# Stacked rows 12 partitions apart, and another global order of the steps, in an eight-core kernel of gated slot attention, causal attention and a mixture of experts

## The chip, the cores and the metric

The kernel runs on all eight cores of one Trainium2 chip. Each core takes four of the 32 sequences and all weights, and the cores don't speak to each other. The time is the device time of the slowest core in microseconds (us). Engines are named as the profile names them: PE is TensorE's matmul, PEld its weight load, DVE is VectorE, ACT is ScalarE, POOL is GpSimd and SP is SyncE, which here only issues DMAs.

## What is computed

For each sequence of 256 tokens by 128 channels, in float32:

```python
# gated slot attention: 8 heads, 16 key channels, 64 slots
q, k, v = silu(x @ Wq), silu(x @ Wk), x @ Wv
log_f = log_sigmoid(x @ Wf1 @ Wf2); s = 1 - exp(log_f)
hk = hk * exp(g_t) + k_t s_t ; ok_t = q_t hk      # a scan over the tokens
qv = softmax(ok)
hv = hv * exp(g_t) + s_t v_t ; ov_t = qv_t hv     # a second scan
x = layernorm(x + (rmsnorm(ov * sigmoid(x @ Wg1 @ Wg2)) * norm_w) @ Wo)
# pre-norm causal attention, 16 heads of 8 channels
x2 = x + softmax(causal(q2 k2 / sqrt(8))) v2 @ Wo2 + bo
# 8 experts of width 512, the best two by a gate, computed densely
out = layernorm(x + x2 + sum_e gate_e * (gelu(nx2 @ fc1_e + b1_e) @ fc2_e + b2_e))
```

## The kernel before

A core does three kinds of work for each of its four sequences. Part A (A0 to A3) is the gated slot attention, part B (B0 to B3) the causal attention, part M (M0 to M3) the eight experts. Each part is cut into steps. The list `SCHEDULE` gives one global order of all 428 steps, and each engine runs the pieces that it has in a step, in just this order (`in_order`). So the order decides what an engine that waits is holding up: whatever stands behind it in the list. SP follows the same list for the DMAs of the steps that have some, and POOL for its own pieces.

Steps of part A that matter here: `proj` and `gf` are the projections; `kt`, `pt0`, `pt1` make the masked products of keys and queries, with masks that POOL multiplies; `gp`, `y0`, `y1`, `dv`, `yt` make decays; `kty0` to `kty2` and `ht0` to `ht2` make the states (each a product on PE, then DVE); `ok0`, `ok1` the first scan's result (17 or 18 small products, then three operations on DVE); `softmax` an exponential on ACT, a product on POOL and a sum on DVE; `qet`, `r0`, `r1`, `ov0`, `ov1` the second scan; `og`, `ot`, `pr`, `x1` the norm, the output projection and the layer norm. `og` has a power on POOL between two pieces of DVE. A0, A2 and A3 use one set of buffers (the arena), A1 another that lies where the experts' weights come later, so those are loaded after `A1.x1`. A2.proj waits for A0.pr, A3.proj for A2.pr.

Steps of part B: `x1c` and `nht` are the layer norm; `pqk` the projection of queries and keys. The score products are made in bfloat16 of float32 values split into three parts. DVE writes the three parts (lines 1095 to 1101), and SP copies them into the stacked tensors `Qst` and `Kst` (lines 474 to 481): six pairs of parts, each for queries and for keys, so twelve DMAs of 64 KB per sequence. One DMA takes 128 partitions of 512 bytes and writes 8 partitions of 16 heads by 512 bytes. The stack has 96 rows (`KMAX`), of which 48 are filled; the rest is zero. `sc0` to `sc11` are the scores and their maxima (PE waits in `sc0` for all twelve DMAs; DVE makes a maximum for each, and PE is at most two ahead); `mt` stacks the maxima with one more DMA; `s0` to `s11` the scores again and their exponentials on ACT; `av`, `tr`, `at`, `pr2`, `nh2`, `lg`, `gate`, `gt` end the attention and make the gates. `B3.x1c` has POOL clear the buffers of B3 (`fill_attn(3)`, seven memsets).

Steps of part M: `up0` to `up15` (two products and two Gelus each), `b2`, `down0` to `down15` (four products, and an addition on DVE into the accumulator), `end0`, `end1` the final layer norm. M(i).up0 waits for the last addition of the sequence before. `W0.w0` to `W0.w3` are single products whose result nobody reads.

Of the kernel before, what the change touches and what calls it, by code (L numbers as in the profile page):

```python
# [62 lines left out]


SCHEDULE = """
A0.proj A1.proj A0.gf A0.kt A0.pt0 A1.gf A0.gp A1.kt A1.pt0 A1.gp A0.y0 A0.y1 W0.w0 A0.pt1 A1.y0 A1.y1 A1.pt1 A0.dv
A1.dv A0.yt0 A0.yt1 A1.yt0 A1.yt1 A0.kty0 A0.kty1 A0.kty2 A1.kty0 A0.ht0 A0.ht1 A1.kty1 A1.kty2 A0.ht2 A0.ok0 A1.ht0
A1.ht1 A1.ht2 A0.ok1 A1.ok0 A0.softmax0 A0.softmax1 A1.ok1 W0.w1 A0.qet0 A0.qet1 A0.r0 A1.softmax0 A0.r1 A1.softmax1
A1.qet0 A0.ov0 A0.ov1 A0.og A0.ot A0.pr A0.x1 A1.qet1 B0.x1c A2.proj A1.r0 A2.gf A1.r1 A1.ov0 B0.nht A2.kt A2.pt0
A1.ov1 A2.gp A1.og B0.pqk A2.y0 A2.y1 A2.pt1 A2.dv A2.yt0 A1.ot A2.yt1 A1.pr A2.kty0 A2.kty1 A2.kty2 A2.ht0 A2.ht1  # L70
A2.ht2 A1.x1 B0.sc0 B0.sc1 A2.ok0 B0.sc2 B0.sc3 A2.ok1 B0.sc4 B0.sc5 B0.sc6 B0.sc7 B0.sc8 B0.sc9 B0.sc10 A2.softmax0
A2.softmax1 A2.qet0 A2.qet1 B0.sc11 A2.r0 B0.mt A2.r1 A2.ov0 A2.ov1 B0.s0 A2.og B0.s1 B0.s2 B0.s3 B0.s4 B0.av0 B0.s5
B0.s6 W0.w2 B1.x1c B0.s7 A2.ot B0.s8 A2.pr B0.av1 B0.s9 B0.s10 B0.av2 A2.x1 B0.s11 A3.proj B0.av3 B0.tr0 B0.tr1 B0.at
A3.gf W0.w3 A3.kt B0.pr2 A3.pt0 B1.nht B0.nh2 A3.gp B0.lg M0.up0 M0.up1 A3.y0 A3.y1 A3.pt1 B1.pqk A3.dv A3.yt0 A3.yt1
B0.gate M0.up2 A3.kty0 A3.kty1 A3.kty2 M0.up3 M0.up4 A3.ht0 M0.up5 A3.ht1 A3.ht2 A3.ok0 A3.ok1 A3.softmax0 A3.softmax1
B0.gt M0.up6 M0.up7 B1.sc0 B1.sc1 A3.qet0 A3.qet1 B1.sc2 B1.sc3 M0.up8 B1.sc4 B1.sc5 M0.up9 B1.sc6 M0.up10 B1.sc7
M0.up11 B1.sc8 B1.sc9 A3.r0 B1.sc10 B1.sc11 A3.r1 M0.up12 M0.up13 A3.ov0 B1.mt M0.up14 M0.up15 A3.ov1 A3.og B1.s0
M0.b2 B1.s1 M0.down0 B1.s2 M0.down1 B1.s3 B1.s4 B1.av0 B1.s5 A3.ot B1.s6 M0.down2 B1.s7 A3.pr B1.s8 B2.x1c A3.x1
B1.av1 B1.s9 B1.s10 B1.av2 B1.s11 M0.down3 B1.av3 B2.nht M0.down4 B1.tr0 M0.down5 B1.tr1 B2.pqk B1.at M0.down6
M0.down7 B1.pr2 M0.down8 M0.down9 M0.down10 M0.down11 M0.down12 M0.down13 M0.down14 B1.nh2 B3.x1c M0.down15 B1.lg  # L80
M1.up0 M1.up1 B3.nht B1.gate B2.sc0 B2.sc1 M1.up2 B2.sc2 B2.sc3 M1.up3 B2.sc4 B2.sc5 M1.up4 B2.sc6 B2.sc7 M1.up5
B2.sc8 B2.sc9 M1.up6 B2.sc10 B2.sc11 M1.up7 B1.gt M1.up8 M1.up9 B2.mt B3.pqk M1.up10 M0.end0 M1.up11 M1.up12 M1.up13
M1.up14 M1.up15 M0.end1 B2.s0 B2.s1 M1.b2 M1.down0 M1.down1 B2.s2 M1.down2 M1.down3 B2.s3 B2.s4 B2.av0 B2.s5 B2.s6
M1.down4 B2.s7 B2.s8 B2.av1 B2.s9 B2.s10 B3.sc0 B3.sc1 M1.down5 B3.sc2 B3.sc3 B2.av2 B3.sc4 B3.sc5 M1.down6 B3.sc6
B3.sc7 M1.down7 B3.sc8 B3.sc9 M1.down8 B3.sc10 B3.sc11 M1.down9 B2.s11 M1.down10 B2.av3 B3.mt M1.down11 B2.tr0
M1.down12 B2.tr1 M1.down13 B2.at B3.s0 B3.s1 B2.pr2 B3.s2 M1.down14 B3.s3 B3.s4 B3.av0 B3.s5 B3.s6 B2.nh2 M1.down15
B3.s7 B3.s8 B3.av1 B3.s9 B3.s10 B2.lg B3.av2 B3.s11 M2.up0 M2.up1 M1.end0 B3.av3 M2.up2 M2.up3 B3.tr0 M2.up4 M2.up5
B3.tr1 M2.up6 B2.gate M2.up7 B3.at M2.up8 M2.up9 B3.pr2 M2.up10 M2.up11 M1.end1 M2.up12 M2.up13 B3.nh2 M2.up14 M2.up15
B2.gt B3.lg M2.b2 M2.down0 M2.down1 M2.down2 M2.down3 M2.down4 M2.down5 M2.down6 M2.down7 M2.down8 M2.down9 M2.down10
M2.down11 M2.down12 M2.down13 M2.down14 M2.down15 M3.up0 M2.end0 M2.end1 M3.up1 M3.up2 M3.up3 M3.up4 B3.gate M3.up5  # L90
M3.up6 M3.up7 M3.up8 M3.up9 M3.up10 M3.up11 B3.gt M3.up12 M3.up13 M3.up14 M3.up15 M3.b2 M3.down0 M3.down1 M3.down2
M3.down3 M3.down4 M3.down5 M3.down6 M3.down7 M3.down8 M3.down9 M3.down10 M3.down11 M3.down12 M3.down13 M3.down14
M3.down15 M3.end0 M3.end1
"""


# [1503 lines left out]
```

## Time and profile before

| | us |
|---|---|
| median of three runs (386.25 to 388.44) | 387.13 |
| the profiled execution | 384.57 |
| its span on the slowest core, from the first to the last instruction | 382.8 |
| PE busy in it | 323.5 |
| DVE busy in it | 206.7 |
| ACT busy in it | 161.5 |
| POOL busy in it | 86.0 |

The profiled execution lies 2.56 us below the median of the runs, and 1.77 us of it lie outside the span. A busy share is of the whole span. Rows of a timeline give the start, the time, the engine, the line and the operation; what stands in brackets is how long the engine was idle before it and what ended the idle time. Neighbouring instructions of one kind are merged in one row. Line 511 is the helper through which nearly all products go, so products are told apart by their tiles: `arena` is part A of sequences 0, 2 and 3, and `hx`, `fc1s`, `fc2s` with `arena`-like shapes before 95 us are part A of sequence 1.

### The profile page before, as it was taken

The page shows a single profiled execution, that of the slowest core. Times are in us where ns is not written, and L with a number is a line of the kernel's source. Part 1 is how long each engine was busy: PE and PEld are TensorE (multiplying, and loading weights), DVE is VectorE, ACT ScalarE, POOL GpSimd, SP SyncE. Part 2 cuts the span into 40 slices and gives each one's busy share as a digit, 9 for nine tenths or more (in the row PEclk, how much of TensorE's full clock was granted, in tenths as well). Part 3 has the DMA queues.
Part 4 walks back from the last instruction along what each step waited for, and adds up shares of the span by engine and source line. Part 5 has one row for each costly group of instructions (what it writes and reads, how often), then busy time and mean ns, then how long its engine had stood idle before and what let it go on. Part 6 is the DMA issues. An engine that isn't in the chain of part 4 may idle for free.

```text
span 382.8 us, 6913 instructions; the slowest of 8 cores (378.8 to 382.8 us)
## 1 busy us (share of the span) xinstructions
PE 323.5 (85%) x2812; PEld 252.0 (66%) x2812; DVE 206.7 (54%) x565; ACT 161.5 (42%) x288; POOL 86.0 (22%) x128
## 2 busy tenths in 40 slices
PE   5759886589687899669889998769999999999894
PEld 4327755455573666338568877548788878896694
DVE  1433795264577732458786357877529525443033
ACT  1793021164011135458565640235750588508700
POOL 2949032445022031332020310520000100000000
PEclk9988996585868658969999999969999999999999
DMA  7100000000439200001500004300540000000000
GB/s 200 40 0 3 1 3 2 14 16 0 51 46 356 80 3 16 0 0 22 62 2 2 4 3 49 34 0 1 52 52 0 4 2 0 16 2 14 0 2 14
DMA packets 11099, 11.18 MB, mean 29 GB/s; under 512 B 892, under 2 KB 10300, under 8 KB 10812
## 3 DMA queue, kind: packets, MB, share of 16 engines
q1 hardware_dynamic: 11068, 10.74, 14.1%
q8 instruction: 22, 0.36, 0.4%
q14 instruction: 9, 0.07, 0.1%
HBM read 6.97 MB, written 0.52 MB: 20 GB/s over the span
## 4 chain that ended last, share of the span: by engine, by line
PE 63%; DVE 22%; ACT 8%; issue 3%; POOL 2%; DMA 1%; POOLq 0%; DVEq 0%; SPq 0%; ACTq 0%
PE ps L511 58%; ACT hx L1362 3%; POOL arena L1457 2%; DVE nmax_attn L1117 1%; DVE arena L995 1%; PE ps L591 1%; DVE arena L994 1%; PE ps L793 1%; DVE arena L990 1%; DMA k_proj<-in_k_proj 1%; DVE arena L983 1%; DVE arena L976 1%; ACT L1257 1%; PE ps L639 1%; DVE at_attn L909 1%
## 5 line engine op out<-in xcount | busy, mean ns | idle before, releaser
L511 PE MATMUL ps<-arena 64*64 64x64 f32 (+11 forms) x890 | 58.7, 265 | 7.5 <-DVE arena L930 3.8
L1362 ACT ACTIVATE hx<-ps,fc1bs 128x256 f32<-128x256 f32 x128 | 53.4, 473 | 22.8 <-PE ps L511 21.9
L511 PE MATMUL ps<-fc2s,hx 128*128 128x128 f32 x512 | 61.5, 275 | 1.7 <-DVE acc L1206 1.6
L511 PEld LDWEIGHTS ps<-fc2s,hx 128*128 128x128 f32 x512 | 59.6, 192 | 2.3 <-issue 2.0
L511 PEld LDWEIGHTS ps<-arena 64*64 64x64 f32 (+5 forms) x890 | 42.8, 153 | 17.6 <-issue 9.6
L1206 DVE SCALAR_TENSOR_TENSOR acc<-ps,gatesm,acc 128x128 f32<-128x128 f32 x64 | 22.2, 349 | 35.0 <-PE ps L511 34.8
L511 PE MATMUL ps<-k_masks 128*128 128x256 bf16 (+1 forms) x96 | 33.2, 346 | 0.0
L511 PE MATMUL ps<-nx2T_attn,fc1s 128*128 128x256 f32 x128 | 32.0, 390 | 0.4 <-ACT hx L1362 0.3
L1320 ACT ACTIVATE pT_attn<-ps 128x512 f32<-128x512 f32 x36 | 20.7, 598 | 26.9 <-PE ps L511 26.8
L1117 DVE TENSOR_REDUCE nmax_attn<-ps 128x2 f32<-128x512 f32 (+1 forms) x36 | 23.6, 687 | 6.7 <-PE ps L511 6.5
L511 PEld LDWEIGHTS ps<-nx2T_attn,fc1s 128*128 128x128 f32 x128 | 23.4, 195 | 4.3 <-ACT hx L1362 1.4
L511 PE MATMUL ps<-Kst_attn,Qst_attn 96*128 96x128 bf16 (+1 forms) x96 | 16.4, 284 | 5.3 <-DVE nmax_attn L1117 4.9
L1485 POOL TENSOR_TENSOR rstdm<-mvm,eps 128x2 f32<-128x2 f32 x4 | 0.8, 194 | 79.2 <-DVE mvm L1219 79.2
L511 PE MATMUL ps<-nx2T_odd,fc1s 128*128 128x256 f32 x64 | 17.4, 410 | 1.1 <-ACT hx L1362 0.9
L1282 ACT ACTIVATE arena<-arena 128x512 f32<-128x512 f32 x6 | 3.8, 632 | 32.1 <-DVE arena L995 32.1
L511 PEld LDWEIGHTS ps<-Kst_attn,Qst_attn 96*128 96x128 bf16 x96 | 8.1, 108 | 13.3 <-DVE nmax_attn L1117 9.0
L511 PE MATMUL ps<-arena,fc1s 128*128 128x256 f32 x64 | 16.0, 392 | 0.9 <-DVE acc L1206 0.4
L1423 POOL TENSOR_TENSOR arena<-arena,k_gates 128x512 f32<-128x512 f32 x12 | 12.5, 1060 | 15.2 <-DVE arena L919 11.0
L1450 POOL TENSOR_TENSOR arena<-arena 128x512 f32<-128x512 f32 x6 | 7.6, 1266 | 35.8 <-ACT arena L1282 35.8
L511 PE MATMUL ps<-Qst_attn,Kst_attn 99*128 99x256 bf16 (+1 forms) x96 | 15.5, 272 | 0.1
L511 PEld LDWEIGHTS ps<-nx2T_odd,fc1s 128*128 128x128 f32 x64 | 12.1, 206 | 4.2 <-ACT hx L1362 2.5
L511 PEld LDWEIGHTS ps<-arena,fc1s 128*128 128x128 f32 x64 | 10.9, 189 | 5.4 <-ACT hx L1362 2.8
(332 smaller groups left out, 553.1 us busy)
## 6 DMA issues: line engine op xcount, KB each, us to landing
fc1s<-in_fc SPq DMA_DIRECT2D x1, 2048.0 KB, 7.4
fc2s<-in_fc SPq DMA_DIRECT2D x1, 2048.0 KB, 12.7
...
```

Source lines behind the costliest of these rows:

```text
L511: return nc.tensor.matmul(o, l, r, start=start, stop=stop, skip_group_check=onto)
L591: last = nc.tensor.transpose(tiles(L.bank[1 + t], hp), tiles(L.Y[:, t, :], hp), ident[:])
L639: last = nc.tensor.transpose(tiles(L.bank[t], hp), tiles(L.thf[:, t, :], hp), ident[:])
L793: last = nc.tensor.transpose(tiles(S.bank[2], g), S.oT2[:, g, t * 128:(t + 1) * 128], ident[:])
L909: last = V.tensor_scalar(o[:, t, :], x[:, t, :], stats[:, t, 0:1], root[:, t:t + 1], ALU.subtract, ALU.mult)
L1117: V.tensor_reduce(o, S.bank[u % 2].rearrange("p (h n) -> p h n", h=n), AX_X, ALU.max).then_inc(S.s_s_max, 1)
L1206: V.scalar_tensor_tensor(acc[:, t, :], bank[6 + (u + 1) % 2][:, 0:128], gatesm[:, t, e:e + 1], acc[:, t, :], ALU.mult, ALU.add).then_inc(s ...
L1320: X.activation(S.pT[:, g % 2, w, :], S.bank[u % 2], ACT.Exp).then_inc(S.s_p_ready, 1)
L1362: last = X.activation(hx[:, e, f, :], bank[6 + (u + 1) % 2][:, k * N:(k + 1) * N], ACT.Gelu, bias=fc1bs[:, e * FC + f:e * FC + f + 1])
L1423: P.tensor_tensor(L.qbd[:, g], L.qk2[:, 0, t * 128:(t + 1) * 128].unsqueeze(1).broadcast_to([128, 4, 128]), headmask[:, 4 * g:4 * g + 4].u ...
L1450: P.tensor_tensor(L.thf[:, t, :], L.okE[:, t, :], L.E[:, t, :], ALU.mult).then_inc(L.s_qe_ready, 1)
L1457: P.tensor_tensor(L.rstdg[:], L.rstdg[:], neghalf[:], ALU.pow).then_inc(s_ms_root, 1)
```

## The change

The first part is one line in SP's `pqk`. A pair's 8 rows lay in 8 neighbouring partitions (0 to 7, 8 to 15 and so on); now they lie 12 partitions apart (row r takes r, r + 12, ... r + 84). There are the same twelve DMAs with the same bytes, and the products read the same 96 rows. The second part is the list: the same 428 steps in another order. Here are its first twenty lines of each; in the rest M2.end0 and M2.end1 go from behind M3.up0 to behind M3.up15, and a few steps of B2 and B3 trade places with expert steps.

```diff
 SCHEDULE = """
-A0.proj A1.proj A0.gf A0.kt A0.pt0 A1.gf A0.gp A1.kt A1.pt0 A1.gp A0.y0 A0.y1 W0.w0 A0.pt1 A1.y0 A1.y1 A1.pt1 A0.dv
-A1.dv A0.yt0 A0.yt1 A1.yt0 A1.yt1 A0.kty0 A0.kty1 A0.kty2 A1.kty0 A0.ht0 A0.ht1 A1.kty1 A1.kty2 A0.ht2 A0.ok0 A1.ht0
-A1.ht1 A1.ht2 A0.ok1 A1.ok0 A0.softmax0 A0.softmax1 A1.ok1 W0.w1 A0.qet0 A0.qet1 A0.r0 A1.softmax0 A0.r1 A1.softmax1
-A1.qet0 A0.ov0 A0.ov1 A0.og A0.ot A0.pr A0.x1 A1.qet1 B0.x1c A2.proj A1.r0 A2.gf A1.r1 A1.ov0 B0.nht A2.kt A2.pt0
-A1.ov1 A2.gp A1.og B0.pqk A2.y0 A2.y1 A2.pt1 A2.dv A2.yt0 A1.ot A2.yt1 A1.pr A2.kty0 A2.kty1 A2.kty2 A2.ht0 A2.ht1
-A2.ht2 A1.x1 B0.sc0 B0.sc1 A2.ok0 B0.sc2 B0.sc3 A2.ok1 B0.sc4 B0.sc5 B0.sc6 B0.sc7 B0.sc8 B0.sc9 B0.sc10 A2.softmax0
-A2.softmax1 A2.qet0 A2.qet1 B0.sc11 A2.r0 B0.mt A2.r1 A2.ov0 A2.ov1 B0.s0 A2.og B0.s1 B0.s2 B0.s3 B0.s4 B0.av0 B0.s5
-B0.s6 W0.w2 B1.x1c B0.s7 A2.ot B0.s8 A2.pr B0.av1 B0.s9 B0.s10 B0.av2 A2.x1 B0.s11 A3.proj B0.av3 B0.tr0 B0.tr1 B0.at
-A3.gf W0.w3 A3.kt B0.pr2 A3.pt0 B1.nht B0.nh2 A3.gp B0.lg M0.up0 M0.up1 A3.y0 A3.y1 A3.pt1 B1.pqk A3.dv A3.yt0 A3.yt1
-B0.gate M0.up2 A3.kty0 A3.kty1 A3.kty2 M0.up3 M0.up4 A3.ht0 M0.up5 A3.ht1 A3.ht2 A3.ok0 A3.ok1 A3.softmax0 A3.softmax1
-B0.gt M0.up6 M0.up7 B1.sc0 B1.sc1 A3.qet0 A3.qet1 B1.sc2 B1.sc3 M0.up8 B1.sc4 B1.sc5 M0.up9 B1.sc6 M0.up10 B1.sc7
-M0.up11 B1.sc8 B1.sc9 A3.r0 B1.sc10 B1.sc11 A3.r1 M0.up12 M0.up13 A3.ov0 B1.mt M0.up14 M0.up15 A3.ov1 A3.og B1.s0
-M0.b2 B1.s1 M0.down0 B1.s2 M0.down1 B1.s3 B1.s4 B1.av0 B1.s5 A3.ot B1.s6 M0.down2 B1.s7 A3.pr B1.s8 B2.x1c A3.x1
-B1.av1 B1.s9 B1.s10 B1.av2 B1.s11 M0.down3 B1.av3 B2.nht M0.down4 B1.tr0 M0.down5 B1.tr1 B2.pqk B1.at M0.down6
-M0.down7 B1.pr2 M0.down8 M0.down9 M0.down10 M0.down11 M0.down12 M0.down13 M0.down14 B1.nh2 B3.x1c M0.down15 B1.lg
-M1.up0 M1.up1 B3.nht B1.gate B2.sc0 B2.sc1 M1.up2 B2.sc2 B2.sc3 M1.up3 B2.sc4 B2.sc5 M1.up4 B2.sc6 B2.sc7 M1.up5
-B2.sc8 B2.sc9 M1.up6 B2.sc10 B2.sc11 M1.up7 B1.gt M1.up8 M1.up9 B2.mt B3.pqk M1.up10 M0.end0 M1.up11 M1.up12 M1.up13
-M1.up14 M1.up15 M0.end1 B2.s0 B2.s1 M1.b2 M1.down0 M1.down1 B2.s2 M1.down2 M1.down3 B2.s3 B2.s4 B2.av0 B2.s5 B2.s6
-M1.down4 B2.s7 B2.s8 B2.av1 B2.s9 B2.s10 B3.sc0 B3.sc1 M1.down5 B3.sc2 B3.sc3 B2.av2 B3.sc4 B3.sc5 M1.down6 B3.sc6
-B3.sc7 M1.down7 B3.sc8 B3.sc9 M1.down8 B3.sc10 B3.sc11 M1.down9 B2.s11 M1.down10 B2.av3 B3.mt M1.down11 B2.tr0
...
+A0.proj A1.proj A0.gf A0.kt A0.pt0 A1.gf A0.gp A1.kt A1.pt0 A1.gp A0.y0 A0.y1 A0.pt1 A1.y0 A1.y1 A1.pt1 A0.dv A0.yt0
+A0.yt1 A0.kty0 A0.kty1 A1.dv A1.yt0 A0.kty2 A1.yt1 A0.ht0 A0.ht1 A1.kty0 A0.ht2 A1.kty1 A1.kty2 A1.ht0 A1.ht1 A0.ok0
+A0.ok1 A1.ht2 A1.ok0 A1.ok1 A0.softmax0 A0.softmax1 A0.qet0 A0.qet1 A0.r0 A1.softmax0 A1.softmax1 A1.qet0 A0.r1 A0.ov0
+A1.qet1 A0.ov1 A0.og A0.ot A0.pr A1.r0 A1.r1 A0.x1 A2.proj A2.gf A2.kt B0.x1c A2.pt0 A1.ov0 B0.nht W0.w0 A1.ov1 A2.gp
+A1.og B0.pqk A2.y0 A1.ot A2.y1 A2.pt1 A1.pr A2.dv W0.w1 A2.yt0 A1.x1 A2.yt1 B0.sc0 B0.sc1 B0.sc2 B0.sc3 B0.sc4 B0.sc5
+A2.kty0 A2.kty1 A2.kty2 A2.ht0 A2.ht1 B0.sc6 A2.ht2 B0.sc7 A2.ok0 B0.sc8 A2.ok1 A2.softmax0 B0.sc9 A2.softmax1 A2.qet0
+B0.sc10 B0.sc11 A2.qet1 W0.w2 A2.r0 W0.w3 A2.r1 B0.mt A2.ov0 A2.ov1 B1.x1c B0.s0 B0.s1 B0.s2 B0.s3 B0.s4 B0.av0 A2.og
+B0.s5 B0.s6 B0.s7 B0.s8 B0.av1 B0.s9 B0.s10 B0.av2 A2.ot B0.s11 A2.pr B0.av3 B0.tr0 A2.x1 A3.proj B0.tr1 B0.at A3.gf
+A3.kt B0.pr2 A3.pt0 B0.nh2 A3.gp B1.nht B0.lg M0.up0 A3.y0 M0.up1 A3.y1 A3.pt1 B1.pqk A3.dv A3.yt0 A3.yt1 M0.up2
+B0.gate A3.kty0 A3.kty1 M0.up3 A3.kty2 A3.ht0 M0.up4 M0.up5 A3.ht1 A3.ht2 M0.up6 A3.ok0 B1.sc0 B1.sc1 A3.ok1 B1.sc2
+B1.sc3 A3.softmax0 A3.softmax1 M0.up7 M0.up8 B1.sc4 B1.sc5 A3.qet0 A3.qet1 B0.gt M0.up9 B1.sc6 B1.sc7 M0.up10 B1.sc8
+M0.up11 B1.sc9 B1.sc10 M0.up12 B1.sc11 A3.r0 A3.r1 M0.up13 M0.up14 B1.mt A3.ov0 M0.up15 A3.ov1 M0.b2 M0.down0 B1.s0
+M0.down1 B1.s1 M0.down2 B1.s2 M0.down3 A3.og M0.down4 B1.s3 B1.s4 B1.av0 B1.s5 B1.s6 M0.down5 B1.s7 B1.s8 B1.av1 B1.s9
+B1.s10 B1.av2 B2.x1c B1.s11 M0.down6 B1.av3 B2.nht A3.ot B1.tr0 M0.down7 B1.tr1 B2.pqk M0.down8 M0.down9 B1.at B1.pr2
+M0.down10 M0.down11 A3.pr M0.down12 M0.down13 B1.nh2 A3.x1 B3.x1c M0.down14 B1.lg M0.down15 B2.sc0 B2.sc1 M1.up0
+M1.up1 B3.nht B2.sc2 B2.sc3 M0.end0 M1.up2 M1.up3 B2.sc4 M1.up4 B2.sc5 B2.sc6 M1.up5 B2.sc7 B2.sc8 M1.up6 B2.sc9
+B2.sc10 M1.up7 B2.sc11 M1.up8 M1.up9 B1.gate M1.up10 M1.up11 B2.mt B3.pqk M1.up12 M1.up13 M1.up14 M1.up15 B1.gt B2.s0
+B2.s1 M0.end1 M1.b2 M1.down0 M1.down1 M1.down2 M1.down3 M1.down4 B2.s2 M1.down5 B3.sc0 B3.sc1 B2.s3 B2.s4 B3.sc2
+B2.av0 B3.sc3 B3.sc4 B2.s5 B2.s6 B3.sc5 B3.sc6 B2.s7 B2.s8 B3.sc7 B3.sc8 B2.av1 B3.sc9 B3.sc10 B2.s9 B2.s10 B2.av2
+B2.s11 B3.sc11 M1.down6 M1.down7 B2.av3 B3.mt M1.down8 B2.tr0 M1.down9 B2.tr1 M1.down10 B2.at B3.s0 M1.down11 B2.pr2
...
 """
...
                 for part in range(PARTS):
                     sp.wait_ge(S.s_parts_ready, nth(attn_turn[b], PARTS, part + 1))
                     for row, (p, r) in enumerate(PAIRS):
-                        at = slice(row * HD, (row + 1) * HD)
+                        at = slice(row, KMAX, KMAX // HD)
                         if p == part:
                             sp.dma_start(S.Qst[at], S.parts[:, part, 0, :]).then_inc(S.s_q_stack, 16)
                         if r == part:
                             sp.dma_start(S.Kst[at], S.parts[:, part, 1, :]).then_inc(S.s_k_stack, 16)
```

## Rows read from the trace of the kernel before

**Rows 1.** The page's head and its first part.

```profile
span 382.8 us, 6913 instructions; the slowest of 8 cores (378.8 to 382.8 us)
PE 323.5 (85%) x2812; PEld 252.0 (66%) x2812; DVE 206.7 (54%) x565; ACT 161.5 (42%) x288; POOL 86.0 (22%) x128
```

**Rows 2.** A window of 10 us: busy time by engine, granted clock, DMA share, GB/s.

```profile
250.00:260.00 10.00, 7.21 (x34) 5.24 (x33) 6.68 (x13) 2.80 (x7) 1.66 (x3) 0.66 0.00 0
```

**Rows 3.** Span and mean granted clock by core.

```profile
core 1: 382.8 us, clock 0.896
core 7: 379.6 us, clock 0.908
```

**Rows 4.** Timeline of SP: first and last of B0's twelve stack DMAs, first of B1's.

```profile
96.64 0.81 SPq L479 DMA_DIRECT2D Qst_attn<-parts_attn  x1
...
104.03 0.62 SPq L479 DMA_DIRECT2D Qst_attn<-parts_attn  x1
...
178.00 0.66 SPq L479 DMA_DIRECT2D Qst_attn<-parts_attn  x1
```

**Rows 5.** Windows: the stack's transfers, their last us, and a load of 512-byte packets.

```profile
110.00:111.00 1.00, 0.33 (x1) 0.14 (x1) 0.86 (x3) 0.00 (x0) 0.00 (x0) 1.00 0.09 10
...
149.30:149.80 0.50, 0.43 (x9) 0.33 (x12) 0.00 (x0) 0.50 (x3) 0.42 (x2) 1.00 0.59 177
...
98.10:110.30 12.20, 8.69 (x47) 8.41 (x47) 5.75 (x16) 1.66 (x4) 3.12 (x8) 0.72 0.57 64
```

**Rows 6.** Timeline of PE: A2.kty0 with kty2, and the first scores of B0.

```profile
107.23 2.45 PE L511 MATMUL ps<-arena 128*128 128x128 f32 x16
...
111.70 0.52 PE L511 MATMUL ps<-Kst_attn,Qst_attn 96*128 96x128 bf16 x4
```

**Rows 7.** Timeline of DVE and POOL: A0's kty0 and r0, A0's masks.

```profile
40.51 0.42 DVE L973 TENSOR_TENSOR arena<-ps,arena 128x256 f32<-128x256 f32 x1 [6.45 <-PE ps L511]
...
58.76 0.68 DVE L1011 SCALAR_TENSOR_TENSOR arena<-ps,k_gates 128x512 f32<-128x512 f32 x1
...
34.52 2.23 POOL L1442 TENSOR_TENSOR arena<-k_gsa,arena 128x128 f32<-128x128 f32 x6 [0.37 <-ACT arena L1270]
```

**Rows 8.** Timeline of PE, 44 to 90 us: A0.ok0, A0.ot, A2.pt0.

```profile
44.43 2.15 PE L511 MATMUL ps<-arena 64*64 64x64 f32 x34 [1.06 <-DVE arena L983]
...
70.67 0.69 PE L682 MATMUL ps<-k_gates,arena 128*128 128x128 f32 x2 [5.71 <-DVE arena L1031]
...
84.61 1.97 PE L511 MATMUL ps<-arena 128*64 128x256 f32 x8 [1.38 <-DVE arena L930]
```

**Rows 9.** Timeline of DVE: A1.pr, and A2's r0 with r1.

```profile
107.48 0.42 DVE L1039 TENSOR_TENSOR fc2s<-ps,fc2s 128x256 f32<-128x256 f32 x1 [6.08 <-PE ps L511]
...
131.25 1.28 DVE L1011 SCALAR_TENSOR_TENSOR arena<-ps,k_gates 128x512 f32<-128x512 f32 x2
```

**Rows 10.** Timeline of PE: B0.tr1; then A3.ok0 and A3.qet1.

```profile
155.52 0.66 PE L793 MATMUL ps<-k_gates,oT_attn 128*128 128x128 f32 x4 [0.68 <-DVE at_attn L1135]
...
186.62 4.24 PE L511 MATMUL ps<-arena 64*64 64x64 f32 x70 [0.87 <-DVE arena L983]
...
195.57 0.66 PE L639 MATMUL ps<-k_gates,arena 128*128 128x128 f32 x4 [1.19 <-POOL arena L1450]
```

**Rows 11.** Timeline of DVE and POOL: B0's gate, B1's lg and gate, the memsets.

```profile
180.73 0.40 DVE L1174 TENSOR_SCALAR gd_attn<-gd_attn 128x2 f32<-128x2 f32 x1
...
245.05 1.76 DVE L1168 CAST topf_attn<-topi_attn 128x16 f32<-128x16 uint32 x1
...
247.08 1.63 DVE L1174 TENSOR_SCALAR gd_attn<-gd_attn 128x2 f32<-128x2 f32 x1
...
244.24 7.54 POOL L1389 MEMSET arena<- 128x256 f32 x7
```

**Rows 12.** Timeline of PE: M1.up2 and B2.sc2.

```profile
249.26 1.13 PE L511 MATMUL ps<-nx2T_odd,fc1s 128*128 128x256 f32 x4 [0.93 <-ACT hx L1362]
253.18 0.61 PE L511 MATMUL ps<-Kst_attn,Qst_attn 96*128 96x128 bf16 x4 [2.79 <-DVE nmax_attn L1117]
```

More of the change, by code:

```diff
@@ L86 @@
[L86 to L90, printed above, removed]
@@ L91 @@
-M3.up6 M3.up7 M3.up8 M3.up9 M3.up10 M3.up11 B3.gt M3.up12 M3.up13 M3.up14 M3.up15 M3.b2 M3.down0 M3.down1 M3.down2
-M3.down3 M3.down4 M3.down5 M3.down6 M3.down7 M3.down8 M3.down9 M3.down10 M3.down11 M3.down12 M3.down13 M3.down14
-M3.down15 M3.end0 M3.end1
+A0.proj A1.proj A0.gf A0.kt A0.pt0 A1.gf A0.gp A1.kt A1.pt0 A1.gp A0.y0 A0.y1 A0.pt1 A1.y0 A1.y1 A1.pt1 A0.dv A0.yt0
+A0.yt1 A0.kty0 A0.kty1 A1.dv A1.yt0 A0.kty2 A1.yt1 A0.ht0 A0.ht1 A1.kty0 A0.ht2 A1.kty1 A1.kty2 A1.ht0 A1.ht1 A0.ok0
+A0.ok1 A1.ht2 A1.ok0 A1.ok1 A0.softmax0 A0.softmax1 A0.qet0 A0.qet1 A0.r0 A1.softmax0 A1.softmax1 A1.qet0 A0.r1 A0.ov0
@@ new lines @@
+B2.av0 B3.sc3 B3.sc4 B2.s5 B2.s6 B3.sc5 B3.sc6 B2.s7 B2.s8 B3.sc7 B3.sc8 B2.av1 B3.sc9 B3.sc10 B2.s9 B2.s10 B2.av2
+B2.s11 B3.sc11 M1.down6 M1.down7 B2.av3 B3.mt M1.down8 B2.tr0 M1.down9 B2.tr1 M1.down10 B2.at B3.s0 M1.down11 B2.pr2
+B3.s1 M1.down12 B3.s2 M1.down13 M1.down14 B3.s3 B3.s4 B3.av0 B3.s5 B3.s6 B2.nh2 M1.down15 B3.s7 B3.s8 M1.end0 B3.av1
+B3.s9 B3.s10 B2.lg B3.av2 B3.s11 M2.up0 M2.up1 B2.gate B3.av3 M2.up2 M2.up3 B3.tr0 M2.up4 M2.up5 B3.tr1 M2.up6 M2.up7
+B3.at M2.up8 M2.up9 B3.pr2 M2.up10 M2.up11 M2.up12 M2.up13 B3.nh2 M2.up14 M1.end1 M2.up15 B2.gt B3.lg M2.b2 M2.down0
@@ L94 @@
+M2.down1 M2.down2 M2.down3 M2.down4 M2.down5 M2.down6 M2.down7 M2.down8 M2.down9 M2.down10 M2.down11 M2.down12
+M2.down13 M2.down14 M2.down15 M3.up0 M3.up1 M3.up2 M3.up3 M3.up4 B3.gate M3.up5 M3.up6 M3.up7 M3.up8 M3.up9 M3.up10
+M3.up11 M3.up12 M3.up13 B3.gt M3.up14 M3.up15 M2.end0 M2.end1 M3.b2 M3.down0 M3.down1 M3.down2 M3.down3 M3.down4
+M3.down5 M3.down6 M3.down7 M3.down8 M3.down9 M3.down10 M3.down11 M3.down12 M3.down13 M3.down14 M3.down15 M3.end0
+M3.end1
 """
```

## The prediction, made before the change was run

> **What bounds the kernel now.** I read the page's head first: PE is busy 323.5 of 382.8 us [rows 1], so PE is the bound on average, with 59 us of holes. The windows of 10 us then show where the holes are not: from about 260 us on PE is nearly always busy, and there an order can give nothing; it must win before that. A window such as 250 to 260 us shows two losses at once: PE busy 7.21 of 10, and a granted clock of 0.66, so that much of the busy time ran at 1.2 GHz in place of 2.4 [rows 2]. The view by core gives the clock a price: core 7 with 0.908 is 3.2 us shorter than core 1 with 0.896 [rows 3], so 0.01 of mean clock goes with some 2.7 us. Last I followed the timelines of PE, DVE, POOL and SP to what ended each hole. Nearly everywhere it is DVE or POOL, almost never the stack: before B0's first score the DMAs are done (the transfers fade out in 110 to 111 us [rows 5], the product starts at 111.70 [rows 6]). So a quicker stack alone gives next to nothing; it gives the list room to place the scores earlier, as a filler.
>
> **The stack's DMAs.** SP issues the twelve of B0 from 96.64 to 104.65 us [rows 4], 0.67 each, but bytes go on until about 110.3 [rows 5], 13.7 us after the first issue. From 98.10 to 110.30 they run at 64 GB/s with 0.57 of the DMA engines' time taken, 112 GB/s for a whole share; a load with packets of the same 512 bytes into all 128 partitions shows 177 at 0.59, 300 for a whole share [rows 5]. So a packet of the stack takes 2.7 times as long, and what differs on the written side is that 8 neighbouring partitions take it all. Bounds: spread rows change nothing (13.7 us), or the transfers keep up with the issue, so that the last of them end about as long after their issue as the first began after theirs (8.0 us of issue and the 1.5 from 96.64 to 98.10: 9.5). At 0.57 times 300, 64 KB would take 0.4 us, under the 0.67 of an issue; I take 9.5 us, the lower bound, as the load is the nearer row.
>
> The load of x in the same rows shows what a spread destination reaches. The Trainium skill, SBUF — State Buffer, section "Door 1: The DMA port swizzle", says that a transfer's rate depends on how many of 16 ports its partitions reach; by its formula 8 neighbouring partitions reach two, and 8 partitions 12 apart reach eight. By it the spread part of a stack DMA would be under the issue time, and the sum would be the same.
>
> **The order, stretch by stretch.** I cost each stretch by the rows' durations laid out in the new order. The steps are the same 428, so no engine's work changes.
>
> Before 65 us: A0.kty0 moves ahead of A1.dv and A1's yt. In the rows DVE idles 6.45 us until 40.51, while POOL's masks for A0 are ready at 36.75 (34.52 + 2.23) [rows 7]. So A0.kty0 to kty2, five operations of 0.42 with small gaps (2.3 us in all), go into the hole. About 1.0 is given back: A0.ok0 stands behind A1.ht1 on PE and can't start before about 44.4, as now [rows 8]. A0.r0 then ends on DVE 1.3 us sooner than its 59.44 [rows 7]. A1.qet1 (0.4) now stands ahead of A0.ov1: -0.9. The hole of 5.71 us before A0.ot (POOL's power) [rows 8] stays whole: the list puts nothing in it.
>
> 73 to 102 us: A1.r0 (1.26) takes the place that A1.qet1 had before A2.proj, and nothing stands any more between A2.proj and A2.gf, so A2.gf waits for ACT's tanh and DVE's product. It ends about 0.2 later. But A2.kt comes directly behind it and DVE copies it while POOL still masks, so A2.pt0 loses its wait of 1.38 [rows 8]; A1.ov0 and B0.nht, of the same length, come behind it, and W0.w0 adds 0.2. A1.ov1, A2.gp and B0.pqk come 1.38 - 0.2 - 0.2 sooner: -1.0. If A2.gf's wait is not covered, it is +1.0.
>
> 102 to 131 us: DVE is the bound here, from A1.pr at 107.48, before which it idles 6.08, to A2.r1 at 132.53 [rows 9]. A1.ot and A1.pr now stand before A2.dv, so A1.pr and A1.x1 on DVE, 2.0 us, go into the hole, and the first six scores stand before A2.kty0. Against the old times they come where A2.kty0 stood, 107.23 [rows 6], with W0.w1's 0.4 and without the 1.9 won so far: 105.7. The stack's first issue comes at 96.64 - 1.9 = 94.7, and 94.7 + 9.5 is 104.2, so PE doesn't wait. Some 0.5 us of new idle time arises before A2.kty0, as PE must finish sc5 first: -1.5.
>
> 138 to 172 us: A3.proj goes between B0.tr0 and B0.tr1 and covers nearly all of the 0.68 that PE waited there [rows 10]: -0.6. A2.og and A2.ot come later on PE, but DVE has little else there.
>
> 185 to 199 us: M0.up6 stands before A3.ok0 and covers its wait of 0.87; four expert and score steps cover the 1.19 before A3.qet1 [rows 10], but the scores now put ahead of A3.ok1 make DVE late, and sc4 will wait about 1.1 for a maximum: together -0.9.
>
> 242 to 254 us: B1.gate leaves the place before B2.sc0 and goes behind sc11. Where it stands now, POOL's seven memsets (244.24 to 251.78) hold up DVE: the gate takes 5.4 us (247.08 to the first maximum at 252.44) against 2.3 for the same work in B0 (180.73 to 183.04) [rows 11], and PE waits 0.93 and 2.79 [rows 12]. But B1.lg now stands ahead of M0.down15 on DVE, so M1.up0, which waits for that addition, waits for lg's cast too (1.76 in the memsets [rows 11]): about 1.5 of PE's time; and B3.nht's two operations stay in the memsets. Net -1.6.
>
> From 260 us on: nothing on the order itself. B3.sc0 stands only about 10.6 us of PE's work behind B3.pqk, as early as the stack can land; M2.end0 and end1 now stand shortly before M3.b2, but DVE has only B3.gt there, and PE waits for M3.up15's Gelu anyway.
>
> The clock: the holes that set it move. The six scores paced by DVE's maxima and the uncovered A2.gf are new half-idle places, the gate's hole is one less. I charge +1.0, somewhat under half of the 2.7 above; the bounds are -2.7 and +2.7.
>
> Sum: -0.9 - 1.0 - 1.5 - 0.6 - 0.9 - 1.6 + 1.0 = -5.5 us. The profiled execution of 384.57 becomes 379.1; put on the median of the runs, 387.13, it is 381.6 us, 1.4% less. A measurement of this kernel tells about 0.5%, or 1.9 us, from no change.
>
> **The rivals.**
> The stack doesn't land sooner (slower than before). Then the new list, which counts on it, waits at all four first scores: B0's at 94.7 + 13.7 = 108.4 against 105.7, 2.7; B1's, where A3.ok0 ends at 188.8 (186.62 [rows 10] and the 2.15 of A0.ok0 [rows 8]) while the bytes come until 178.0 [rows 4] + 13.7 = 191.7, 2.9; B3's 13.7 less the 10.6 of work in front of it, 3.1; B2's list has more work in front, some 0.5. That is 9.2, so -5.5 + 9.2 = +3.7: 390.8 us. It decides from a landing 12 us after the first issue on, where the waits eat the gain. For it: neither the source side nor the count of packets changes. Against it: 300 against 112 above. Chance 0.11. The Trainium skill speaks for this one in SBUF — State Buffer, "The DMA setup-cost knee": a transfer of some 64 KB pays mostly a fixed cost of about 2 us and doesn't see the ports' rate; with overlapping DMAs the 5.7 us of bytes behind the last issue speak against it.
>
> The waits only move (no change). DVE's work from 107 to 132 us [rows 9] is the same in any order, and each filler put forward is missing behind. If half of each stretch's gain comes back as a new wait, and the clock costs its bound of 2.7, it is -3.3 + 2.7 = -0.6: 386.5. For it: 5.71 before A0.ot stays, and DVE ends nearly every hole. Chance 0.17.
>
> The clock follows the holes (a larger gain). If the gate's hole takes the low clock in 250 to 260 us with it, that window's 0.34 of lost clock over 7.21 busy us gives back some 2.5, and the +1.0 falls away: -9.0: 378.1. For it: that window has both, holes and low clock. Against it: the hole before A0.ot stays. Chance 0.24.
>
> My own case (379 to 385 us) has the other 0.48.
>
> **Range.** 376 to 388 us takes in the larger gain with 2 us beyond, and no change with 1.5 beyond; it leaves out the unimproved stack and a little on both sides. Faster by over 0.5% (under 385.2): my case, the larger gain, a part of the waits: 0.73. Within 0.5%: 0.15. Slower: 0.12.
>
> **What the profile after would show.** The twelve issues still take 8 us, and the bytes end within 10 us of the first; no first score waits for the stack. A0.kty0 on DVE some 3 us earlier, A0.ov0 about 1.4. A hole of nearly 6 us still before A0.ot. A2.r0 on DVE some 3 us earlier. B1.gate in about 2.4 us behind the memsets, and instead a wait of M1.up0 for DVE. M0.up0 some 4 us earlier, M2.up0 some 6. I would be wrong if transfers still trail the issue by 5 us, if DVE's idle time before B0's scores only changes its place, or if the mean clock moves by more than 0.01.

## The result, and the profile after

The changed kernel took 374.93 us (median of 4 runs, 372.97 to 375.67), the kernel before 387.34 (4 runs beside it): ratio 0.969, 95% interval 0.962 to 0.975. The prediction, 381.6 with a range of 376 to 388, had the sign and not the size. The profiled execution took 375.12, so rows are compared at 384.57 less 375.12, 9.45 us. The ratios leave out executions in which one die ran disturbed.

The page's head and its PE line after [rows 1], and the view by core [rows 3]:

```profile
span 373.3 us, 6900 instructions; the slowest of 8 cores (362.8 to 373.3 us)
PE 317.5 (85%) x2799; PEld 248.5 (67%) x2812; DVE 202.7 (54%) x565; ACT 160.8 (43%) x288; POOL 85.6 (23%) x128
```

```profile
core 1: 365.7 us, clock 0.935
core 2: 373.3 us, clock 0.906
...
core 4: 362.8 us, clock 0.935
```

Seven cores end at 363 to 367 us, one at 373.3. In each of the four executions one core (core 2, 6, 1 and 2) ends 5 to 8 us behind the median core, and in one of them a second does. The median core went from 380.9 to 365.7 us, the slowest, which is the time, only from 382.8 to 373.3. So two things need an explanation: what all cores won, and what one core loses again.

The core left behind loses most of it between 100 and 150 us. Up to 60 us the granted clock is 0.94 to 0.97 on all cores (0.94 on core 2); from 100 to 150 us it is 0.69 on core 2 and 0.84 to 0.89 on the other seven. These are the windows of core 1 and core 2 (window, its length, busy PE, PEld, DVE, ACT, POOL, clock, DMA share, GB/s):

```profile
100.00:150.00 50.00, 42.25 (x472) 29.33 (x472) 29.64 (x76) 13.39 (x25) 11.20 (x17) 0.87 0.33 101
```

```profile
100.00:150.00 50.00, 43.37 (x408) 31.11 (x410) 27.28 (x64) 10.37 (x20) 9.67 (x14) 0.69 0.31 101
```

The stack: SP's timeline [rows 4], the windows [rows 5], the first scores on PE [rows 6].

```profile
97.64 0.80 SPq L479 DMA_DIRECT2D Qst_attn<-parts_attn  x1
...
105.01 0.61 SPq L479 DMA_DIRECT2D Qst_attn<-parts_attn  x1
```

```profile
98.00:109.50 11.50, 8.25 (x38) 7.01 (x39) 6.21 (x17) 0.73 (x3) 2.29 (x6) 0.67 0.26 68
107.00:108.00 1.00, 1.00 (x5) 1.00 (x6) 0.60 (x2) 0.15 (x1) 0.00 (x0) 0.50 0.00 0
```

```profile
109.94 0.63 PE L511 MATMUL ps<-Kst_attn,Qst_attn 96*128 96x128 bf16 x4
```

The last bytes are gone by 107 us, some 9.4 us after the first issue (13.7 before). At a share of 0.26 of the DMA engines' time 68 GB/s were moved, which is 261 for a whole share (112 before). The first product has no wait for the DMA in front of it.

The front, where the prediction moved A0.kty0 and A2.pt0: DVE [rows 7, 9], then PE [rows 8, 10].

```profile
36.85 0.42 DVE L973 TENSOR_TENSOR arena<-ps,arena 128x256 f32<-128x256 f32 x1 [2.50 <-POOL arena L1442]
...
58.29 0.69 DVE L1011 SCALAR_TENSOR_TENSOR arena<-ps,k_gates 128x512 f32<-128x512 f32 x1
...
133.45 1.29 DVE L1011 SCALAR_TENSOR_TENSOR arena<-ps,k_gates 128x512 f32<-128x512 f32 x2 [0.81 <-PE ps L511]
```

```profile
70.72 0.69 PE L682 MATMUL ps<-k_gates,arena 128*128 128x128 f32 x2 [5.64 <-DVE arena L1031]
...
79.83 1.98 PE L511 MATMUL ps<-k_gates,arena 128*128 128x512 f32 x4 [0.96 <-DVE arena L919]
...
83.42 1.08 PE L511 MATMUL ps<-arena 128*64 128x256 f32 x8 [1.38 <-DVE arena L930]
...
187.60 2.15 PE L511 MATMUL ps<-arena 64*64 64x64 f32 x34
```

A0's states come 3.7 us sooner on DVE. But A2.pt0 keeps its wait of 1.38, A2.gf (79.83) has a new one of 0.96, and A2.r0 comes later (at 133.45, before at 131.25). The hole before A0.ot, a stretch in which PE waits, is still 5.64 us. A3.ok0 (187.60) no longer waits.

M1's first products: DVE and POOL [rows 11], then PE [rows 12].

```profile
243.07 0.17 DVE L1168 CAST topf_attn<-topi_attn 128x16 f32<-128x16 uint32 x1
243.16 0.35 DVE L1206 SCALAR_TENSOR_TENSOR acc<-ps,gatesm,acc 128x128 f32<-128x128 f32 x1
...
257.14 0.16 DVE L1174 TENSOR_SCALAR gd_attn<-gd_attn 128x2 f32<-128x2 f32 x1
```

```profile
242.85 7.52 POOL L1389 MEMSET arena<- 128x256 f32 x7
```

```profile
243.62 1.93 PE L511 MATMUL ps<-nx2T_odd,fc1s 128*128 128x256 f32 x8
245.59 0.44 PE L702 MATMUL ps<-k_gates,arena 128*128 128x128 f32 x2
```

The cast that I thought would hold up M1.up0 took 0.17 us and not 1.76. M1.up0 doesn't wait, and the gate, now behind the memsets, runs undisturbed. One window, from the end of M0.down15 to that of M1.up15, of before and then of after:

```profile
243.56:273.35 29.79, 24.86 (x129) 18.60 (x128) 22.81 (x59) 14.71 (x34) 8.73 (x10) 0.89 0.09 11
```

```profile
242.90:263.90 21.00, 20.77 (x121) 16.37 (x120) 17.00 (x49) 14.72 (x34) 8.02 (x10) 1.00 0.04 10
```

The stretch is 8.8 us shorter: 4.7 us of PE's idle time are gone, and 4.1 of its busy time. In the kernel before, it holds a piece at 1.2 GHz (a clock of 0.50, on core 1) that the changed kernel lacks:

```profile
251.80:258.60 6.80, 5.42 (x22) 4.11 (x23) 4.38 (x9) 0.84 (x2) 0.00 (x0) 0.50 0.00 0
```

The four products of an expert step take 1.91 us in this piece (at 254.86) and 1.03 behind it (at 259.74), and each starts twice as long after the one before it. So about half of the 5.42 busy us, 2.7, is what the low clock cost. Of the other 1.4, B1.lg's products are 0.4: they now stand ahead of M0.down15 and so ahead of the window. The last 1.0 isn't traced to single products.

### The profile page after: what moved, and what is told of

Read it like the earlier page. It is cut to its first block, busy times and chain, and to the rows that moved or that the text cites. A ratio compares the mean times of both kernels' runs of the same rounds, so it can differ in the third digit from the quotient of the medians.

```text
span 373.3 us, 6900 instructions; the slowest of 8 cores (362.8 to 373.3 us)
## 1 busy us (share of the span) xinstructions
PE 317.5 (85%) x2799; PEld 248.5 (67%) x2812; DVE 202.7 (54%) x565; ACT 160.8 (43%) x288; POOL 85.6 (23%) x128
## 4 chain that ended last, share of the span: by engine, by line
PE 69%; DVE 16%; ACT 8%; issue 2%; POOL 2%; DMA 1%; POOLq 0%; DVEq 0%; SPq 0%; ACTq 0%
PE ps L511 64%; ACT hx L1362 3%; DVE nmax_attn L1117 1%; DVE arena L995 1%; PE ps L591 1%; DMA k_proj<-in_k_proj 1%; DVE arena L994 1%; PE ps L793 1%; DVE arena L990 1%; PE ps L639 1%; POOL arena L1457 1%; DVE nh_attn L909 1%; DVE at_attn L909 1%; ACT L1257 1%; DVE arena L983 1%
## 5 line engine op out<-in xcount | busy, mean ns | idle before, releaser
L511 PE MATMUL ps<-arena 64*64 64x64 f32 (+11 forms) x890 | 60.6, 274 | 5.8 <-DVE arena L930 3.8
L511 PE MATMUL ps<-k_masks 128*128 128x256 bf16 (+1 forms) x83 | 25.6, 308 | 0.0
L1469 POOL TENSOR_TENSOR rstd_attn<-mv_attn,eps 128x2 f32<-128x2 f32 x6 | 1.2, 194 | 64.9 <-DVE mv_attn L1062 64.9
L511 PE MATMUL ps<-Kst_attn,Qst_attn 96*128 96x128 bf16 (+1 forms) x96 | 14.3, 257 | 2.0 <-DVE nmax_attn L1117 1.4
L511 PE MATMUL ps<-nx2T_odd,fc1s 128*128 128x256 f32 x64 | 15.7, 383 | 0.1
```

The lines of the kernel that those rows point to most:

```text
L511: return nc.tensor.matmul(o, l, r, start=start, stop=stop, skip_group_check=onto)
```

## The experiments

All kernels have the rows 12 partitions apart unless said otherwise; "steps" are places of the list. Code is cut to what changes. Each time is the slowest core's, with its ratio to the kernel before on the same chip (medians 385.1 to 387.2).

**The spacing and the list, each alone.**

```diff
-                        at = slice(row * HD, (row + 1) * HD)
+                        at = slice(row, KMAX, KMAX // HD)      # spacing_alone: old order
```

> The old order of the steps with rows 12 partitions apart. Theory of the list (the gain comes from the new order, above all from the stretch of M1's first products; the quicker stack only lets the list stand): the bytes end about 9.5 us after the first issue in place of 13.7, nobody waits for them, and the time stays within 0.5% of the kernel before, 385 to 389 us. Rival (the sooner landing is itself the gain): 375 to 381 us.

387.16 us, ratio 1.005 (0.995 to 1.015). The sooner landing by itself changes nothing that these runs can tell.

```diff
-                        at = slice(row, KMAX, KMAX // HD)
+                        at = slice(row * HD, (row + 1) * HD)   # list_alone: new order
```

> The new order with the rows as before, 8 neighbouring partitions. If the new order needs the sooner landing, the first scores of B0, B1 and B3 wait some 2 to 3 us each and B2's under 1, in all up to 9 us: 381 to 384 us. Rival (the order has enough work in front of each first score even for the slow landing): 374 to 377 us, like the changed kernel.

393.68 us, ratio 1.024 (1.017 to 1.031): slower than before, and by more than I thought. PE's timeline on its slowest core shows the wait at each of the four first scores (B0 to B3; in brackets the idle time and what ended it):

```profile
112.91 0.59 PE L511 MATMUL ps<-Kst_attn,Qst_attn 96*128 96x128 bf16 x4 [2.93 <-DMA Qst_attn<-parts_attn]
...
193.93 0.61 PE L511 MATMUL ps<-Kst_attn,Qst_attn 96*128 96x128 bf16 x4 [4.18 <-DMA Qst_attn<-parts_attn]
...
252.30 0.61 PE L511 MATMUL ps<-Kst_attn,Qst_attn 96*128 96x128 bf16 x4 [3.78 <-DMA Qst_attn<-parts_attn]
...
286.87 0.61 PE L511 MATMUL ps<-arena 96*128 96x128 bf16 x4 [4.74 <-DMA arena<-arena]
```

Together they are 15.6 us, of the 18.8 between this kernel and the changed one. So each edit needs the other: the list wins what it wins only if the bytes land sooner.

**The list cut in two behind M0.up0.** The edit in words, against the old list:

```diff
-SCHEDULE: steps 1 to 143 old, 144 to 428 old
+front_new: steps 1 to 143 new, 144 to 428 old
+rest_new:  steps 1 to 143 old, 144 to 428 new
```

> Rows spread; the first 143 steps (to M0.up0) in the new order, the rest in the old. Theory of two parts (M1's stretch gives some 9 us on each core, the front up to M0.up0 gives 8 on most cores but nothing on the slowest, which runs the front at a lower clock): slowest core 384 to 388 us, the median of the cores some 7 us shorter than before's. Rival (the front gives the gain on the slowest core as well): 378 to 381 us.

> Rows spread; the first 143 steps in the old order, the rest in the new. Theory of two parts: the whole gain of M1's stretch, 376 to 380 us, on all cores alike. Rival (the front carries the gain): 384 to 388 us.

The front alone: 385.28 us, 1.000 (0.992 to 1.008), but its median core ends at 375.1 us (the median over five executions), where that of the spacing alone ends at 382.0 (over three). The rest alone: 377.29, 0.980 (0.973 to 0.988), its median core at 373.1. On the median core the parts nearly add up, 6.9 and 8.9 against 16.4 for both; on the slowest the front gives nothing by itself. This is what the theory of two parts expected. The cores of the rest alone still lie apart (362.4 to 376.3 us in one execution), as those of the spacing alone do (371.6 to 385.4).

**M1's stretch alone.** Again in words:

```diff
-SCHEDULE: steps 244 to 277 (M1.up0 to M1.up15) old
+mid_new:  these 34 steps new, all others old
```

> Rows spread; the old order but for the 34 steps from M1.up0 to M1.up15 (positions 243 to 276), which stand in the new order. Theory of M1's stretch: these 34 steps alone bring some 9 us, 377 to 380 us, and that stretch of PE lasts 20 to 21 us in place of 29. Rival (the rest of the order must be new as well, so that the work before it comes at another time): 383 to 388 us.

380.02 us, 0.983 (0.974 to 0.992). The stretch lasts 22.93 us in place of 29.79, a little more than the 20 to 21 expected. So 34 steps make most of the gain of the whole rest.

**What in these steps: the gate, the scores, or the memsets.**

```diff
-M1.up0 M1.up1 B3.nht B2.sc2 B2.sc3 M0.end0 ... M1.up9 B1.gate M1.up10
+M1.up0 M1.up1 B3.nht B1.gate B2.sc2 B2.sc3 M0.end0 ... M1.up9 M1.up10      # gate_back, from the changed kernel
```

> The changed kernel with one step put back: B1.gate stands right behind B3.nht again and not behind M1.up9. Theory of the gate in the memsets: the gate takes 5 us again, PE waits for the maxima behind it, the low clock follows: 381 to 385 us. Rival (the two first scores of B2 ahead of M1.up0 are what counts): 374 to 377 us.

380.42 us, 0.981 (0.972 to 0.990), 5.5 above the changed kernel and a little under the 381 to 385 expected. The rows there are DVE's timeline, three of POOL's seven memsets, and PE's wait for the maximum behind the gate:

```profile
243.81 1.85 DVE L1174 TENSOR_SCALAR gd_attn<-gd_attn 128x2 f32<-128x2 f32 x1
245.69 0.17 DVE L1175 RECIPROCAL gd_attn<-gd_attn 128x2 f32<-128x2 f32 x1
245.89 0.17 DVE L1176 TENSOR_TENSOR gd_attn<-gd_attn 128x2 f32<-128x2 f32 x1
246.09 1.43 DVE L1178 TENSOR_SCALAR gates_odd<-k_attn,topf_attn,gd_attn 128x8 f32<-128x8 f32 x1
247.55 0.97 DVE L1179 TENSOR_SCALAR oh_attn<-k_attn,topf_attn,gd_attn 128x8 f32<-128x8 f32 x1
```

```profile
243.79 1.83 POOL L1389 MEMSET arena<- 96x2048 f32 x1
...
245.69 1.80 POOL L1389 MEMSET arena<- 32x2048 f32 x1
...
247.54 0.96 POOL L1389 MEMSET arena<- 128x1024 f32 x1
```

```profile
250.12 0.39 PE L511 MATMUL ps<-Kst_attn,Qst_attn 96*128 96x256 bf16 x2 [3.12 <-DVE nmax_attn L1117]
```

Three operations of DVE (1.85, 1.43 and 0.97) take 4.25 us in place of 0.74. Each of them starts in a memset and ends within 0.05 us of that memset's end. The Trainium skill, GPSIMD Engine Reference, section "Specifications", says that POOL's way to SBUF is shared with VectorE and contends with instructions in a two-port mode or with two inputs from SBUF. That POOL can hold up DVE agrees with the rows of TENSOR_SCALAR; in which mode these ran, no row shows. The TENSOR_TENSOR at 245.89, with two inputs and inside a memset by the trace, took its 0.17 all the same (spans on POOL are rough).

```diff
-... B3.nht B1.gate B2.sc0 ... M1.up7 B1.gt M1.up8 M1.up9 B2.mt ... M1.up15 M0.end1
+... B3.nht B2.sc0 ... M1.up7 M1.up8 M1.up9 B1.gate B2.mt ... M1.up15 B1.gt M0.end1   # gate_moved, from the old order
```

> Rows spread and the old order, with two steps moved: B1.gate behind M1.up9, and B1.gt, which needs it, behind M1.up15, as in the new order. Theory of the gate in the memsets: most of the 9 us of M1's stretch, 378 to 381 us. Rival (the scores ahead of M1.up0 are what counts): 384 to 388 us.

```diff
 def x1c_(b):
     root_b(b, attn[b].mv, attn[b].rstd, s_x1c_var, s_x1c_root)
-    if b == 3:
-        fill_attn(3, s_late_filled)
+def gate(b):
+    if b == 1:
+        pool.wait_ge(s_gates_ready, nth(1))
+        fill_attn(3, s_late_filled)        # memsets_late: POOL, old order
```

> Rows spread and the old order; the gate stays where it was, but POOL begins its seven memsets for B3 only when the gate is done. Theory of the gate in the memsets: the gate takes 2.3 us in place of 5.4 and most of the holes behind it go, 379 to 383 us. Rival (the gate's place among the scores costs, whatever POOL does): 385 to 388 us.

```diff
-M1.up0 M1.up1 B3.nht B1.gate B2.sc0 B2.sc1 M1.up2
+B2.sc0 B2.sc1 M1.up0 M1.up1 B3.nht B1.gate M1.up2      # scores_ahead, from the old order
```

> Rows spread and the old order, with only B2.sc0 and B2.sc1 put ahead of M1.up0; B1.gate stays in its old place. Theory of the gate in the memsets: little, 384 to 387 us, for the later maxima still stand behind the gate. Rival (the two scores ahead of M1.up0 carry a good part, since their maxima are then done before the memsets): 379 to 383 us.

| | us | ratio (95%) | stretch | PE busy in it | clock |
|---|---|---|---|---|---|
| spacing alone, old order | 387.16 | 1.005 (0.995, 1.015) | 29.81 | 24.83 | 0.89 |
| gate moved | 381.38 | 0.987 (0.980, 0.995) | 24.20 | 22.00 | 1.00 |
| memsets late | 379.93 | 0.980 (0.970, 0.990) | 23.47 | 23.21 | 0.93 |
| scores ahead | 383.72 | 0.994 (0.991, 0.997) | 25.68 | 22.16 | 1.00 |
| gate back in the new order | 380.42 | 0.981 (0.972, 0.990) | 25.96 | 22.66 | 0.93 |
| the changed kernel | 374.93 | 0.969 (0.962, 0.975) | 21.00 | 20.77 | 1.00 |

(Stretch and PE busy are us, on the slowest core of the profiled execution.) With the memsets late the gate stays among the scores and runs in 2.2 us (247.17 to 249.33), and PE has 0.26 us of holes. So it was the memsets beside the gate, and beside the cast and B3.nht ahead of it, and not the gate's place.

The gate moved alone shows what its hole costs: of the 5.6 us that the stretch loses, 2.8 are idle time of PE and 2.8 are busy time, with the clock at 1.00 in place of 0.89. The hole of 2.79 is gone there and the low clock with it; a hole of 1.00 and one of 0.93 stay. But not every hole takes the clock down: with the scores ahead PE has 3.5 us of holes in the stretch at a clock of 1.00. The two scores ahead shorten the stretch by 4.1 us, but less of that reaches the end: 0.6% to the kernel before, between my two expectations. The repairs overlap: 5.6, 6.3 and 4.1 us each, 8.8 for all the new order does.

**The front: does its clock follow PE's holes?** The kernel has spare products (`W0.w`) that nobody reads. More of them in a hole keep PE busy there; the work is otherwise the same.

```diff
-... A0.og A0.ot ... A2.pt0 A1.ov0 B0.nht ... A2.y0 A1.ot
+... A0.og (14 W0.w) A0.ot ... A2.pt0 A1.ov0 (4 W0.w) B0.nht ... A2.y0 (8 W0.w) A1.ot   # warm_three
```

The first run is the changed kernel again.

> The changed kernel once more, as it is, to have more executions of it and the spread of its cores beside the kernels of this batch. 373 to 377 us; in each execution one or two cores 5 to 8 us behind the median core, at a mean clock near 0.906 in place of 0.93.

> The changed kernel with 26 more spare products on PE (their results are read by nobody), each some 0.2 us at the high clock: 14 in the hole of 5.64 us before A0.ot, 8 in that of 3.39 before A1.ot, 4 in that of 1.53 before B0.nht. Theory that the front's low clock follows PE's holes: the low stretches after 61, 88 and 101 us grow shorter on all cores, the core that is left behind catches up, 368 to 372 us. Rival (what makes the low clock is the slow work between the holes, or the spare products push the steps behind them back): 374 to 380 us.

> As the kernel with 26 spare products, and 13 more: 3 before A2.gf, 4 before A2.pt0, 4 before A2.qet0, 2 before B0.sc11, in holes of 0.9 to 1.4 us. Theory of the holes: 1 to 3 us less than with the 26 alone. Rival: the small holes are filled up by more than they hold, 1 to 2 us longer than with the 26 alone.

Again: 374.41 us (six runs, 368.63 to 377.06), 0.963 (0.956 to 0.971). In five of the six a core ends 6 to 10 us behind the median one; in the sixth, the one of 368.63, none does (362.5 to 366.8).

With 26 spare products: 364.38 us (363.46 to 366.73), 0.946 (0.943 to 0.950), below my expectation. With 39: 363.85, 0.945 (0.941 to 0.948), not told apart from 26, where I had expected 1 to 3 us. The core left behind is gone: with 26, none ends more than 3.5 us behind the median. B0's first score now waits 1.33 us for the stack again, so with PE that much sooner the landing counts once more. Three of the cores with 26:

```profile
core 0: 361.1 us, clock 0.949
...
core 4: 355.7 us, clock 0.959
...
core 6: 362.3 us, clock 0.946
```

Which hole, and is the order part of it? The first 14 alone, in the new and in the old order:

```diff
-... A0.og A0.ot
+... A0.og (14 W0.w) A0.ot      # warm_one: new order; warm_one_old: old order
```

> The changed kernel with the first 14 of the spare products alone, in the hole before A0.ot. If this one hole decides in which way a core goes through the front, most of the gain of the 26: 365 to 368 us, all cores within 4 us. Rival (each hole makes its own low stretch behind it): about half, 368 to 372 us.

> The old order, rows spread, with the same 14 spare products before A0.ot. If the front's low clock is a matter of that hole and not of the order, the old order gains as much from them as the new one: 377 to 381 us, and the new order stays ahead by the 9 us or so of M1's stretch and some 2 to 3 of the front. Rival (the new order's own steps free the clock in the front): 383 to 387 us.

New order: 372.36 us, 0.959 (0.951 to 0.967), cores from 361.2 to 372.0 in the profiled execution. The left-behind core stays, so here the other holes count as well; the time lies at the upper end of the rival's 368 to 372. Old order: 378.64, 0.983 (0.975 to 0.990), all cores between 371.7 and 376.0. The windows from 80 to 100 us, of the left-behind core with 14 and of the slowest with 26 (clock third from the end):

```profile
80.00:100.00 20.00, 13.79 (x116) 9.47 (x116) 12.13 (x26) 7.78 (x8) 6.14 (x7) 0.68 0.06 15
```

```profile
80.00:100.00 20.00, 16.12 (x171) 12.75 (x172) 14.53 (x35) 8.73 (x11) 7.60 (x11) 1.00 0.13 33
```

From 100 to 150 us these two cores have 0.68 and 0.83.

The front from the first product of A0.ov1 to the end of M0.up0, by windows of that length in each kernel:

| kernel, core | length | PE busy | clock |
|---|---|---|---|
| before, slowest | 111.99 | 87.13 | 0.71 |
| spacing alone, slowest | 111.68 | 86.30 | 0.72 |
| changed, slowest | 112.76 | 85.19 | 0.73 |
| changed, core 1 | 103.99 | 76.71 | 0.82 |
| 14 spare products, old order, slowest | 102.48 | 80.96 | 0.82 |
| 26 spare products, new order, slowest | 101.83 | 81.81 | 0.84 |

In these six rows the length goes with the clock and hardly with the order: at 0.71 to 0.73 it is 112 to 113 us in either order, at 0.82 to 0.84 it is 102 to 104.

## Why the prediction was wrong

The table goes by the prediction's stretches. It gives, in us, how much later PE ends the stretch's last step in the changed kernel than in the kernel before, less the same for the stretch ahead of it; a minus is a gain. The slowest core is set against the slowest (in brackets core 1 against core 1):

| stretch | forecast | measured |
|---|---|---|
| before 65 us, to A0.ov1 | -0.9 | +0.1 (-1.3) |
| 73 to 102, to B0.pqk | -1.0 | +0.9 (+0.5) |
| 102 to 131, to A2.ov1 | -1.5 | +1.5 (-5.1) |
| 138 to 172, to M0.up0 | -0.6 | -1.6 (-2.0) |
| 185 to 199, to M0.up15 | -0.9 | -1.5 (-1.5) |
| 199 to 242, to M0.down15 | 0 | -0.1 (-0.1) |
| 242 to 254, to M1.up15 | -1.6 | -8.8 (-8.8) |
| from there | 0 | 0.0 (+1.2) |

**The stack** did what was forecast: its bytes end after 9.4 us against 9.5, and no first score waits for it. The rival in which it doesn't land sooner was put at 390.8 us; the list with the old rows gave 393.7. Its sign was right, but its waits at B1, B2 and B3 were too small, most of all B2's 0.5: the new list puts B2.sc0 and sc1 ahead of M1.up0, and I had counted the work of M1 in front of them. The Trainium skill, SBUF — State Buffer, section "Door 1: The DMA port swizzle", says that the rate depends on how many ports the partitions reach; 261 against 112 GB/s agrees. The section "The DMA setup-cost knee" of that page of the Trainium skill, by which small transfers don't see the ports' rate, is not borne out for twelve of 64 KB that overlap.

**The failed step is 242 to 254 us.** "Net -1.6" should have been -8.8, in three parts.

First, I took the holes of 0.93 and 2.79 [rows 12] and set against them a wait of M1.up0 for lg's cast, 1.76 long. That length was no property of the cast: in the kernel before, it started at 245.05 in a memset and ended with it.

```profile
244.98 1.80 POOL L1389 MEMSET arena<- 96x2048 f32 x1
```

In the new order the cast starts 0.22 us after the first memset, which is one of two that last 0.31, and takes 0.17. The two scores that now stand between M0.down15 and M1.up0 also give PE work meanwhile.

Second, I left B3.nht in the memsets with its price. But a third hole of before, 1.00 us ahead of its product, is gone too (no bracket at 245.59). The three holes make the 4.7 us of idle time. Of these only the 2.79 is the gate's: the 0.93 ended with ACT's Gelu [rows 12]. It stays when the gate alone is moved and in the 34 new steps alone (22.93 us); with all of the rest new the stretch is 20.99 and it is gone. So it goes with steps outside this stretch; with which, no run shows.

Third, I charged the clock in a term of its own (+1.0) and not where the row showed it. The window of 250 to 260 us has its 0.66 [rows 2] because of the gate's hole, as the gate moved alone shows, and 243 to 264 us now has 1.00: 2.7 us. The rival "the clock follows the holes" had that window, with 2.5 us, and still took over the -1.6 as it stood. The last 1.4 us are B1.lg's 0.4, now counted ahead of the stretch, and 1.0 that stays open.

**The front's terms** did not come true on the slowest core: from the start to M0.up0 they add up to -4.0, and it lost 0.9. A2.pt0's wait didn't go, since A2.gf is later by its own new wait; the prediction had this case, as +1.0, and 73 to 102 us came out at +0.9. The scores brought forward didn't shorten 102 to 131 us on this core, where its clock fell behind that of the others. So the sum missed by only 4.0 us because the errors went both ways: 7.2 too little for M1's stretch, 0.7 for the two stretches ahead of it and 1.0 too much for the clock, against 4.9 too much gain in the front.

What the new order does in the front is to let most cores through at a higher clock (the front alone takes the median core to 375.1 us), and 14 spare products do as much for the old order (371.7 to 376.0). The forecast of one span for all cores missed this: most cores won some 15 us, and the time is that of the one which didn't. By the price of [rows 3], 2.7 us for 0.01, the median core's 0.896 to 0.929 stands for 8.9 of its 15.2 us. I had named a mean clock that moves by more than 0.01 as what would make me wrong; on the slowest core it moved by 0.010, on the median one by 0.033.

Why one core and not another is left behind is open. The Trainium skill, TensorE: Matmul & The Clock Gate, "Part 1: The HAM clock gate", says that one kernel meets different numbers of slow products from run to run; that agrees with the cores here, which have the same work and 0.906 beside 0.935, and of which core 2, 6, 1 and 2 was behind in the four executions.
